# A hybrid block of attention, recurrence and feed-forward: the second layer norm and the inputs of the recurrence move into the first transformer block

## What was changed

The stages of the second layer norm and of the recurrence's inputs become stages of the first transformer block (`units`, with a step list of their own in `STEPS` and offsets in every engine's list). All steps and offsets of that block are new, also those of the items and groups. The two separate programs are gone; what is behind the last unit (logarithm, scan, half-decay products) is now the end of the block. Each projection and each pair of mixed inputs has semaphores of its own. The buffers of time mixing are now allocated at fixed offsets, some over buffers of the transformer block that are dead by then, with waits for `qk_done`, `v_done`, `sims_done` and `pv_done` of the last item; three memsets stand at the beginning of the block on GpSimd. The first layer norm now also waits for the weights of time mixing. The block over 5 tiles keeps its order.

```diff
 STEPS = {
-    8: ([0, 22, 48, 69, 94, 123, 171, 201, 316, 338, 364, 385, 413, 461, 486, 509],
-        [362, 423, 482, 569, 760, 778, 828, 872]),
+    8: ([-135, -93, -52, -8, 29, 73, 154, 199, 361, 409, 447, 487, 530, 609, 653, 694],
+        [62, 135, 219, 344, 710, 766, 811, 845],
+        [1237, 1323, 1417, 1512]),
...
 # (GpSimd)
+            def unit_consts(u):
+                if u == 0:
+                    pool_wait("qk_done", last)
+                    pool_wait("v_done", last)
+                    pool_wait("sims_done", last)
+                    nc.gpsimd.memset(b.xT[:, 0:1], 0.0).then_inc(sem["b_consts"], 1)
+                    nc.gpsimd.memset(b.ones[:, :], 1.0).then_inc(sem["b_consts"], 1)
...
+            if b is not None:
+                nc.gpsimd.memset(b.k_lev[:, :, :, :, :], 0.0)
+                nc.gpsimd.memset(b.acc[:, :, :, :], 0.0)
+                nc.gpsimd.memset(b.r_t[:, :, :, :], 0.0)
+                nc.gpsimd.memset(b.s[:, 0, :], 0.0)
...
 # vector
+            def sum_and_stats(u):
...
+                dve_wait("f_out_ready", group_at(s.group_with(s.count + TILES * u + 1)))
+                nc.vector.tensor_tensor(mem.x[:, tiles(u)], mem.x[:, tiles(u)], mem.ua[:, tiles(u), :],
+                                        ALU.add).then_inc(sem["b_ln_summed"], 1)
+                dve_wait("b_ln_summed", u + 1)
+                for t in range(u * TILES, (u + 1) * TILES):
+                    done = nc.vector.bn_stats(mem.stats[:, t, :], mem.x[:, t, :])
...
+            def unit_normalise(u):
+                dve_wait("b_ln_rstd", u + 1)
+                for t in range(u * TILES, (u + 1) * TILES):
+                    done = nc.vector.tensor_scalar(mem.ua[:, t, :], mem.x[:, t, :], mem.moments[:, t, 0:1],
+                                                   mem.rstd[:, t:t + 1], ALU.subtract, ALU.mult)
+                done.then_inc(sem["b_ln_ready"], 1)
...
             s.run({
                 8: [
-                    (groups, 15, normalise), (groups, 0, stats), (items, 334, update),
-                    (items, 283, invert_sums_0), (items, 271, invert_sums_1), (items, 240, kT),
-                    (items, 196, rotate), (groups, 30, hnT), (items, 168, hT), (groups, 83, output),
-                    (items, 253, mask_and_max_1), (groups, 62, gate), (items, 212, sum_squares),
-                    (items, 253, mask_and_max_0)],
+                    (items, -27, invert_sums_1), (groups, -84, normalise), (units, -463, unit_normalise),
+                    (groups, -66, hnT), (items, -96, kT), (units, -162, key_norms), (items, -226, hT),
+                    (groups, -107, stats), (items, -176, rotate), (items, -64, mask_and_max_1),
+                    (items, 33, update), (units, -109, keys_normalised), (units, -275, mixed_1),
+                    (units, -230, mixed_2), (items, -47, invert_sums_0), (items, -163, sum_squares),
+                    (units, -303, mixed_0), (groups, 16, output), (groups, -21, gate),
+                    (items, -76, mask_and_max_0), (units, -211, decay_input), (units, -504, sum_and_stats),
+                    (units, -383, differences)],
...
 # scalar: new stages of the units, among them
+            def tanh_mix(u):
+                mem.tables(GELU, EXP_TANH)
+                act_wait("b_mix_done", u + 1)
...
 # tensor
+            def mixed_read():
+                for pair in range(3):
+                    before = issued.get(f"miu_{pair}", 0)
+                    if before:
+                        wait(f"b_xd_part_{pair}", parts(pair, before - 1))
...
             def bank3_free():
                 read("v_ready", "values")
                 read("oT_ready", "values_by_probs")
                 group_read("f_out_ready", "down")
+                mixed_read()
...
+            def turn_x(u):
+                wait("b_ln_ready", u + 1)
+                bank0_free()
...
+            def mix(u):
+                wait("b_xm_ready", u + 1)
+                bank12_free()
...
+            def miu(pair, u):
+                wait("b_mix_ready", u + 1)
+                bank3_free()
+                bank4_free()
...
             s.run({
                 8: [
-                    (groups, 104, down), (items, 261, transpose_q), (items, 337, values_by_probs),
-                    (items, 210, queries_keys), (items, 188, transpose_u), (items, 324, transpose_probs_0),
-                    (items, 276, values), (items, 320, transpose_probs_1), (groups, 80, up_gate),
-                    (items, 354, out_proj), (items, 274, sims), (groups, 19, shift_rows),
-                    (groups, 49, transpose_hn), (items, 260, transpose_k), (groups, 82, up_value)],
+                    (items, -140, queries_keys), (units, -124, project_low_a), (items, 49, transpose_probs_0),
+                    (units, -160, project_r), (items, -43, values), (units, -94, square_sums),
+                    (units, -81, project_g), (groups, 36, up_value), (items, 53, transpose_probs_1),
+                    (groups, 70, down), (units, -112, project_k), (items, -20, sims), (units, -152, decay),
+                    (units, -161, project_low_kw), (groups, 22, up_gate), (items, -46, transpose_q),
+                    (units, -95, project_v), (units, -77, project_gate), (items, -180, transpose_u),
+                    (units, -163, miu_2), (units, -148, project_low_g), (units, -345, turn_x),
+                    (items, 68, values_by_probs), (units, -245, miu_0), (groups, -49, shift_rows),
+                    (items, -47, transpose_k), (units, -198, miu_1), (units, -47, spread_norms),
+                    (groups, -6, transpose_hn), (units, -265, mix), (items, 89, out_proj)],
...
-        bases = transformer(0, sequence, 0, (0, 0, [0] * 4), None, f_done)
-
-        with ExitStack() as phase:
-            a = AttnBMemory(nc, phase, weights_b)
-            with ExitStack() as stage:
-                a.stage_one(nc, stage)
-                layernorm(nc, mem, sem, sequence, len(sequence), mem.ua, b_done)
-                with semaphores(nc, B1_SEMS) as sem_b:
-                    time_mixing_inputs(nc, mem, a, sem_b)
...
+        a = AttnBMemory(nc, nc.sbuf_base, weights_b)
+        a.stage_one()
+        bases = transformer(0, sequence, 0, (0, 0, [0] * 4), (f_done, b_done), a)
+        a.stage_two()
+        with semaphores(nc, B2_SEMS) as sem_b:
+            recurrence(nc, mem, a, sem_b)
```

More of the change, by code:

```diff
@@ L2 @@
 from functools import partial
+import math
 import numpy as np
@@ L172, in __init__ @@
         self.group_of = {k: q for q, k in enumerate(self.group_step)}
+        self.unit_of = {k: u for u, k in enumerate(unit_step)}
     def layer(self, g):
@@ L227, in __call__, with transformer_layers, has_output, made @@
             self.seen[name] = count
-def transformer_layers(nc, mem, f, sem, s, restart):
+def transformer_layers(nc, mem, f, sem, s, restart, b=None):
     at, group_at = s.at, s.group_at
-    items, groups = s.item_of, s.group_of
+    items, groups, units = s.item_of, s.group_of, s.unit_of
+    last = at(len(s.begin) - 1)
+    def has_output(u):
+        return (u + 1) * TILES > RESTART
+    def made(kind, u):
+        return u if kind in ("r", "low_g", "g", R, G) else u + 1
+    def parts(pair, u):
+        return 2 * (u + 1) - (pair != 1)
+    def kinds_of(pair, u):
+        return [g for g in PAIRS[pair] if has_output(u) or g not in (R, G)]
+    def cols(u):
+        return slice(u * COLS, (u + 1) * COLS)
+    def half(i):
+        return slice(i * HALF, (i + 1) * HALF)
+    def tiles(u):
+        return slice(u * TILES, (u + 1) * TILES)
+    def mixed_bank(g):
+        return mem.bank45[:, 0:COLS] if g % 2 else mem.bank3[:, 0:COLS]
+    def projected_bank(kind):
+        return mem.bank45[:, 512:512 + COLS] if kind in ("r", "low_a", "v", "gate") else mem.bank67[:, 0:COLS]
+    late_bank = mem.bank67[:, 512:512 + COLS]
     def src(layer):
@@ L311, in _ @@
             }[s.count])
+            if b is not None:
+                pool_wait("pv_done", last)
+                nc.gpsimd.memset(b.q_lev[:, :, :, :, :, :], 0.0)
+                base = LEVELS * 3 * D
+                for level in range(LEVELS):
+                    begins = b.e_in[:, :, 3 * D * level:3 * D * level + D].rearrange("p r (n m) -> p r n m", m=1 << level)
+                    nc.gpsimd.memset(begins[:, :, :, 0:1], 0.0)
+                nc.gpsimd.memset(b.e_in[:, :, base:base + P].rearrange("p r (c s) -> p r c s", s=C)[:, :, :, 0:1], 0.0)
         @block.vector
@@ new lines, in keys_normalised @@
+            def keys_normalised(u):
+                dve_wait("b_bc_done", u + 1)
+                nc.vector.tensor_tensor(b.ar[:, 0, cols(u)], b.k_raw[:, u % 2, :], late_bank, ALU.mult).then_inc(sem["b_k_ready"], 1)
+                dve_wait("b_k_ready", u + 1)
+                dve_wait("b_read_gate", u + 1)
+                dve_wait("pv_done", last)
```

(128 more changed lines are left out.)

581 lines of the change are left out of this document (251 added, 330 removed), and 1 row of the table STEPS.

## What the kernel has to compute

```python
x = x + attn_a(layernorm(x))            # linear attention
x = x + ffn(layernorm(x))               # transformer, DEPTH = 2 layers (below)
x = x + attn_b(layernorm(x))            # time mixing (below)
x = x + ffn(layernorm(x))               # the same transformer again

# one layer of ffn
h = shift_token(x); q, k, v = split(h @ wqkv)
q = l2norm(q) * qs; k = l2norm(k) * ksc; q, k = rotary_xpos(q, k)
x = x + local_attention(q, k, v) @ wo   # window 64, 8 heads of 64
h = norm(shift_token(x)) * lg + lb
a, g = split(h @ w1 + b1)
x = x + (a * gelu(g)) @ w2 + b2

# attn_b: the inputs of the recurrence
dx = x_last - x                         # x_last: x shifted by one token
mix = tanh((x + dx * x_miu) @ x_A).reshape(..., 6, 32)
miu = lambdas + einsum('btgk,gkc->gbtc', mix, x_B)
r_in, w_in, k_in, v_in, a_in, g_in = x[None] + dx[None] * miu
v = v_in @ vW.T;  r = r_in @ rW.T;  g = tanh(g_in @ g_A) @ g_B
w = -softplus(-(w_miu + tanh(w_in @ w_A) @ w_B)) - 0.5
k = k_in @ kW.T + tanh(k_in @ k_A) @ k_B;  k = k / norm(k)
a_gate = sigmoid(a_time + a_in @ a_A @ a_B) * 2.0
kk = k * exp(min(w * 0.5, 0))
y = wkv7(r, w, kk, v, -k, k * a_gate)   # the recurrence
# then a group norm of y, a bonus, the product with g and oW
```

## Where the time went without the edit

| | before |
|---|---|
| median time, 3 runs | 614.56 us |
| the profiled execution's own time | 621.77 us |
| its span, slowest core (core 5) | 620.0 us |
| spans of the 8 cores | 609.3 to 620.0 us |
| mean granted TensorE clock, core 5 | 0.863 |
| TensorE (PE) busy | 463.7 us, 75% |
| VectorE (DVE) busy | 407.5 us, 66% |
| ScalarE (ACT) busy | 298.0 us, 48% |
| GpSimd (POOL) busy | 287.7 us, 46% |

### Profiler output for the unedited kernel

How to read it: one execution, slowest core, us unless ns; L and a number is a source line. 1 busy time by engine, 2 the same in 40 slices (tenths; PEclk the granted TensorE clock), 3 DMA queues, 4 the chain that set the end, 5 groups by cost and what they waited for, 6 DMA issues and landing times. The chain is left out here.

```text
span 620.0 us, 15968 instructions; the slowest of 8 cores (609.3 to 620.0 us)
## 1 busy us (share of the span) xinstructions
PE 463.7 (75%) x6394; PEld 338.1 (55%) x6394; DVE 407.5 (66%) x1045; ACT 298.0 (48%) x908; POOL 287.7 (46%) x381
## 2 busy tenths in 40 slices
PE   2643588999778999837993389898735598866986
PEld 1443246777446777733552267676521356743775
DVE  3545579886798886654545878774364786468754
ACT  0420159887348987112245346553200487435971
POOL 2702358773466684124232974510142665237831
PEclk9967589999988999976797578989755899999999
DMA  7910001110001110000000000000000011000110
GB/s 224 281 49 1 0 22 34 42 27 11 0 20 34 36 35 11 1 1 1 0 2 1 3 4 5 4 5 4 2 2 0 0 41 34 6 1 19 36 26 23
DMA packets 11114, 16.22 MB, mean 26 GB/s; under 512 B 2336, under 2 KB 6304, under 8 KB 10912
## 3 DMA queue, kind: packets, MB, share of 16 engines
q1 hardware_dynamic: 11040, 15.20, 9.4%
HBM read 8.57 MB, written 0.33 MB: 14 GB/s over the span
## 5 line engine op out<-in xcount | busy, mean ns | idle before, releaser
L553 ACT ACTIVATE probs<-logits,neg_max 128x128 f32<-128x128 f32 x208 | 80.9, 393 | 7.4 <-DVE neg_max L342 7.3
L651 PE MATMUL bank<-wqkv,hT 128*128 128x512 f32 x104 | 63.1, 738 | 24.2 <-DVE rot_s L387 19.1
L271 POOL TENSOR_TENSOR rot_c<-rot_c,rot_s 128x1024 f32<-128x1024 f32 x26 | 61.3, 2359 | 21.0 <-DVE rot_s L387 21.0
L254 POOL TENSOR_TENSOR probs<-probs,sums 128x512 f32<-128x512 f32 x52 | 54.0, 1040 | 32.6 <-DVE sums L354 32.6
L277 POOL TENSOR_TENSOR rot_c<-rot_c,rnorm 128x1024 f32<-128x1024 f32 x26 | 49.5, 1903 | 26.9 <-ACT rnorm L537 25.9
L513 ACT ACTIVATE sq<-bank 128x1024 f32<-128x1024 f32 x26 | 26.5, 1020 | 73.0 <-PE bank L651 72.9
L651 PEld LDWEIGHTS bank<-wqkv,hT 128*128 128x128 f32 x104 | 21.3, 227 | 48.9 <-issue 43.6
L337 DVE TENSOR_TENSOR logits<-bank,mask 128x512 f32<-128x512 f32 x52 | 35.4, 681 | 9.6 <-PE bank L742 9.4
L758 PE MATMUL bank<-hnT,w 128*128 128x256 f32 (+1 forms) x168 | 38.7, 372 | 2.4 <-DVE rot_s L387 1.8
L553 ACT ACTIVATION_READ_ACCUMULATOR probs<-logits,neg_max 128x1 f32 x208 | 39.6, 191 | 0.0
L742 PE MATMUL bank<-kT,qT 64*64 64x128 f32 x832 | 30.5, 287 | 11.1 <-ACT qT L527 8.0
(11 more groups left out here) (287 smaller groups left out, 1184.1 us busy)
## 6 DMA issues: line engine op xcount, KB each, us to landing
v<-v SPq DMA_DIRECT2D x48, 128.0 KB, 2.3
wqkv<-in_wqkv_dram SPq DMA_DIRECT2D x1, 1536.0 KB, 14.3
rope_raw<-in_rope_dram SPq DMA_DIRECT2D x1, 1024.0 KB, 9.0
w<-in_w_dram SPq DMA_DIRECT2D x1, 682.0 KB, 15.2
a_x<-in_x_own_dram SPq DMA_DIRECT2D x2, 256.0 KB, 4.3
x_res<-in_x_ring_dram SPq DMA_DIRECT2D x1, 512.0 KB, 10.4
wo<-in_wo_dram SPq DMA_DIRECT2D x1, 512.0 KB, 16.8
a_weights<-in_a_w_dram SPq DMA_DIRECT2D x1, 448.0 KB, 5.0
```

What stands on the lines that cost most here:

```text
L254: nc.gpsimd.tensor_tensor(f.probs[:, g % 4, heads], f.probs[:, g % 4, heads], f.sums[:, g % 4, 1, heads].unsqueeze(2).to_broadcast([P, H / ...
L271: nc.gpsimd.tensor_tensor(f.rot_c[:, g % 2], f.rot_c[:, g % 2], f.rot_s[:, g % 2], ALU.add).then_inc(sem["rot_summed"], 1)
L553: last = nc.scalar.activation(f.probs[:, g % 4, h, :], f.logits[:, g % 2, h, :], ACT.Exp, bias=f.neg_max[:, g % 4, h:h + 1], accum_out=f.s ...
L651: last = nc.tensor.matmul(mem.bank12[:, a * 512:(a + 1) * 512], f.hT[:, c0:c0 + P], mem.wqkv[:, s.layer(g), a * 512:(a + 1) * 512], start= ...
```

## A guess before measuring

TensorE was taken to bound the block (108.48 of 120 us busy), with about 69 us from block to recurrence; 9.7 + 5 less 1 gives about 13.7 us off 614.56, so 600.9 us, range 591 to 610.

## On the chip

New time over old: 0.970, so faster.

The changed kernel took 599.25 us (median of 4 runs, 597.84 to 600.18) against 614.96 us before (4 runs, 614.19 to 617.28). The ratio is 0.970, with a 95% interval of 0.966 to 0.974: 15.7 us faster.

The account below looks back on a forecast made before the run.

Parts of the forecast that it names:

- Step 1: Between the block's last residual add and first mix: layer norm, two boundaries, first unit's transposes, copy and differences leave path, 9.7 us.
- Step 2: First mix to last spread of the norms, some 52 us: shrinks by 5 us through fewer waits and a clock that holds.
- Step 3: In the first transformer block: new order and three extra waits per bank take 1 us off the gain.
- The prediction's way to the other side: Whole block reordered: TensorE busy 84% instead of 90%, 15 us more, kernel ends about 616 us; slower by over 0.2%: 0.10.
- Step 4: Behind the units, before the recurrence: the tail of logarithm, scan and products stays at about 8 us.

## Afterwards

### Why the prediction was right, and where it missed

The forecast was 600.9 us, 13.7 us faster; measured were 599.25 us, 15.7 us faster (ratio 0.970, 0.966 to 0.974).

**The main cause is the hole on TensorE that the merge closes.** Before, no matmul of the units ran between the block's last residual add and the first mix, 9.8 us, apart from the first transposes; after, the first mix starts 0.6 us ahead of that add. On a second chip, where TensorE's clock was only 0.81 for 80 us of the block, and with the block's new order in both, the separate stages took 621.68 us and the merged kernel 607.70 us: 14.0 us for the merge. (The two come from two sets of runs, in which the kernel before took 627.5 and 629.2 us; from the block's start to the recurrence the traces show 278.0 and 264.4 us, 13.6 us for the merge.) The new order without the merge brought 5.8 us there (627.48 to 621.68 us).

**Step 1: the layer norm, the boundaries and the first unit's start leave the path, 9.7 us.** Right: 10.4 us. With all units' stages issued behind the block, but in the same program, the first mix still came 5.0 us behind the last add. So about half of the 10.4 us (4.8 us) comes from leaving out the boundaries and from starting on two tiles instead of waiting for the norm of eight, and the other half (5.6 us) from doing the first unit's norm during the last groups.

**Step 2: 5 us less for the units' own stretch (52 us from first mix to last spread of the norms), by fewer waits and a clock that holds.** Too large, and mostly one of the two reasons. From first mix to last spread the median core went from 47.6 to 44.3 us, 3.3 us, and 1.1 us of that was lost again in the tail, so that from first mix to recurrence 2.2 us are left (55.9 to 53.7 us). The windows of exactly this stretch, before on core 2 and on core 5, then after on core 2:

```profile
279.20:326.79 47.59, 41.64 (x184) 25.40 (x185) 22.46 (x55) 17.94 (x50) 15.40 (x21) 0.93 0.00 1
```

```profile
281.19:332.69 51.50, 45.52 (x184) 27.21 (x185) 22.55 (x55) 18.04 (x50) 15.42 (x21) 0.85 0.00 0
```

```profile
261.88:306.18 44.30, 42.23 (x187) 24.77 (x185) 25.10 (x71) 16.24 (x47) 15.47 (x24) 1.00 0.00 1
```

TensorE's idle time did fall, from 5.95 to 2.07 us, but its busy time rose from 41.64 to 42.23 us although its clock was higher, so fewer waits did not shorten the stretch by as much. The clock's part is shown by a pair: with the units issued in their new order behind the block, and the clock falling, first mix to recurrence took 56.3 to 56.6 us; with 18 transposes of the identity added it took 53.8 us on the four cores whose clock stayed at 1.00 in the stretch, and 54.4 to 55.7 us on the four where it did not. That is up to 2.7 us. An estimate from the two windows of before says the same: 0.08 of clock cost 3.9 us there, so the 0.07 from 0.93 to 1.00 would be worth about 3.4 us, as much as the whole 3.3 us. What the old order of the units takes at a clock of 1.00 was not run, so a share of the waits is not excluded. The windows of core 2, first before, then after, on the first chip (hole and stretch up to the last spread), show it:

```profile
269.00:279.00 10.00, 0.69 (x2) 0.29 (x2) 7.20 (x30) 1.66 (x2) 5.43 (x8) 0.64 0.00 1
279.00:299.00 20.00, 17.31 (x63) 9.57 (x64) 9.63 (x24) 5.25 (x16) 7.12 (x8) 0.84 0.00 0
299.00:327.00 28.00, 24.55 (x124) 16.05 (x123) 12.97 (x32) 12.90 (x34) 8.69 (x16) 0.99 0.00 1
```

```profile
262.00:272.00 10.00, 8.61 (x34) 4.06 (x33) 8.10 (x27) 2.37 (x8) 2.64 (x5) 1.00 0.01 2
272.00:292.00 20.00, 20.00 (x92) 12.64 (x91) 11.42 (x31) 7.63 (x23) 8.04 (x12) 1.00 0.01 1
292.00:307.00 15.00, 14.20 (x64) 8.24 (x62) 5.57 (x17) 7.04 (x20) 5.61 (x8) 1.00 0.00 0
```

TensorE was busy 0.69 of 10 us in the hole before, and the clock in the next 20 us was 0.84; after the change there is no hole, and it is 1.00. The Trainium skill's page "TensorE: Matmul & The Clock Gate" (section "What's actually happening") calls the throttled state the default, which activity releases; both pairs of traces, before and after the change and without and with the added transposes, agree. The prediction's 52 us was also read from core 5, the slowest, whose first mix to last spread took 51.5 us where the median core took 47.6 us, so there was less to win on the others than the number suggested.

**Step 3: 1 us off for the block's new order and the extra waits per bank.** Wrong in sign, and the largest miss. The block went from 208.9 to 202.2 us, 6.7 us shorter. The new order does that without the merge: with it alone, on the second chip, the block took 202.1 and 204.1 us on the two cores at full clock, and 7.0 us less than before at 0.81 (218.3 to 211.3 us). The units' extra waits cost nothing: there the block took 211.3 us without them and 211.3 us with them. The prediction had read "90% busy" as full. That was a mean over 100 to 220 us; over the whole block it was 86%. The windows of the whole block, core 2, before and after:

```profile
60.42:269.35 208.93, 179.94 (x1788) 131.69 (x1788) 158.78 (x330) 131.83 (x415) 117.01 (x104) 0.94 0.09 20
```

```profile
60.31:262.49 202.18, 179.81 (x1793) 130.81 (x1794) 160.87 (x348) 134.60 (x418) 123.56 (x114) 0.95 0.09 21
```

The busy time is the same; the idle time fell from 29.0 to 22.4 us, and that is the whole difference. The longest single waits stood at the change from the first to the second layer. In the kernel before, TensorE's timeline of core 2 has these two:

```profile
180.05 1.99 PE L742 MATMUL bank<-kT,qT 64*64 64x128 f32 x32 [3.70 <-ACT qT L527]
188.56 0.66 PE L634 MATMUL bank<-ident,probs 128*128 128x128 f32 x4 [2.06 <-DVE kT L393]
```

After the change neither is there; the longest waits from 160 to 200 us are these:

```profile
173.25 1.95 PE L985 MATMUL bank<-wqkv,hT 128*128 128x512 f32 x4 [1.27 <-DVE rot_s L482]
...
180.41 1.53 PE L1092 MATMUL bank<-hnT,w 128*128 128x256 f32 x6 [2.07 <-DVE rot_s L482]
```

The windows of 100 us (100 to 200) of core 2 on the second chip have TensorE busy 91.62 us before and 96.45 us after. The prediction's way to the other side, an order that leaves TensorE busy 84% and ends at 616 us, had the right quantity and the wrong direction: the order moved TensorE's busy share, and upwards.

**Step 4: the tail of about 8 us stays.** About right: from the last spread to the recurrence 8.3 us before and 9.5 us after. After the change the tail hangs on the last absolute value on ScalarE and the table load behind it, not on the spread: on core 2 DVE's step that takes in the logarithm (309.82) waited 0.50 us for it. Before, the same step (329.52) followed at once on DVE's work behind the spread, and the logarithm had been ready at 328.95. From the end of that absolute value it is 9.7 us before and 8.9 us after on core 2.

**The sum.** 9.7 + 5 - 1 = 13.7 us forecast; 10.4 + 2.2 + 6.7 = 19.3 us in the traces of the first chip, and 15.7 us in its timed medians. The total was near by luck: a term too large by 2.8 us stood beside one too small by 7.7 us, and the timed gain fell 3.6 us short of the traced one; for that last part no cause is shown. On the second chip the timed gain was 21.5 us, with 21.1 us between block start and recurrence.

### What to carry to other kernels

A boundary between two stages is worth more than its own microseconds: count the engine's idle time from the last work before it to the first behind it, and add the time that the bound engine then runs at a lower clock. A mean of 90% busy says nothing on whether an order can be improved; take the busy share over the whole stage (86% here), and look in the timeline for single waits of 2 to 4 us on the bound engine, here at the change of layer, before calling the stage full. And where stages of the next phase are slipped into an in-order queue, each place matters: with the first unit's normalise just ahead of the last group's on DVE, about 3.4 us were lost by the trace, though no run moved that stage alone.

### What the runs showed of the hardware

On the second chip the granted clock stood between its two levels (0.50, which is 1.2 GHz, and 1.00, which is 2.4 GHz): 0.81 from 100 to 180 us on all 8 cores of all six traces, except for cores 0 and 1 of the run with the new order alone, which had 1.00 while cores 2 and 3 of the same die had 0.81. It is no mean over stretches at 0.50 and at 1.00: on core 2 of the changed kernel each window of 10 us from 80 to 180 us has 0.81. On the first chip the cores had 0.98 to 1.00 from 100 to 180 us, with the same kernels; why the chips differ is not shown. The Trainium skill's page "TensorE: Matmul & The Clock Gate" (section "Seeing it yourself") gives a current limit of 13/16 of the clock, 81.2%, for a whole die; the value agrees with these rows, but in that run one die had both clocks. The price is plain: in one execution the same block took 202 and 204 us on the two cores with 1.00 and 211.0 to 211.6 us on the six with 0.81.

On DVE, an operation slowed down beside a memset on GpSimd. In the tail of the changed kernel, core 2, the memset of 2560 elements runs while DVE's `tensor_scalar` over `b_w` is at work; the last row is the same operation in the kernel before, on the same core of the first chip:

```profile
306.06 2.23 POOL L401 MEMSET b_q_lev<- 128x2560 f32 x1
...
306.91 0.42 DVE L639 TENSOR_TENSOR b_ar<-b_k_raw,bank 128x256 f32<-128x256 f32 x1 [2.27 <-PE bank L1218]
307.37 0.43 DVE L643 SCALAR_TENSOR_TENSOR b_kb<-b_gate,b_ar 128x256 f32<-128x256 f32 x1
307.71 1.61 DVE L667 TENSOR_SCALAR b_w<-b_w 128x512 f32<-128x512 f32 x2
...
308.23 0.45 POOL L405 MEMSET b_e_in<- 128x128 f32 x5
308.60 0.11 POOL L406 MEMSET b_e_in<- 128x8 f32 x1
```

```profile
328.85 0.76 DVE L1346 TENSOR_SCALAR b_w<-b_w 128x512 f32<-128x512 f32 x2
```

The memset ends at 308.29, 0.58 us after the DVE operation's start, and that operation ends 0.85 us later than its 0.76 us would have it; shorter memsets follow until 308.71. All 8 cores of this trace show the same 1.6 us. The two DVE operations ahead of it (L639 and L643) ran beside the same long memset in 0.42 and 0.43 us, and the same two took 0.42 us each in the kernel before, so not every DVE operation is slowed. No run moved the memset away, so the cause is read from the overlap alone. The page "SBUF — State Buffer" of the Trainium skill (section "SBUF: two separate sides") calls the port pair that the two engines share an exclusive lock for a whole instruction; these rows agree in kind. It cost nothing here, since the next operation waited for ScalarE's logarithm.
